# Graph kernel: a GpSimd gating product issued at another moment, and the last stage by pairs of tiles with its addition on TensorE

## The diff under test

In the edge stage the gating of a step is one product over all four row blocks and one addition, where it was four and two. It also waits until VectorE has summed the step ahead, and it now comes before the fetches of the next step, where it came behind them.

In the last stage every sub-step handles two tiles. The softmax-weighted product moves from GpSimd to VectorE. The residual addition moves from VectorE to a PSUM bank: ScalarE copies the residual rows into the bank, and TensorE adds the aggregate by a product with the identity. Statistics and normalisation read the bank. GpSimd keeps the scatter and its index copies.

In the diff, lines of context and removed lines of the last stage are left out; the removed functions stand in the kernel before.

```diff
@@ -1209,19 +1209,18 @@
 
                 def gate(u, s):
                     pool.wait_ge(u_in[s], (u - s) * 32 + 64)
+                    if after(u, 1):
+                        pool.wait_ge(u_sum, u)
                     pool.sem_inc(pool_hop, 1)
-                    for k in range(4):
-                        c = u_hc[s][:, k, 0:U].rearrange("p (t d) -> p t d", t=3)
-                        g.tensor_tensor(c, c, u_hc[s][:, k, MULT:MULT + 3].unsqueeze(2).to_broadcast([P, 3, P]),
-                                        ALU.mult).then_inc(u_scaled, 1)
-                    for h in range(2):
-                        pool.wait_ge(u_scaled, u * 4 + (2 * h + 2))
-                        pool.sem_inc(pool_hop, 1)
-                        sl = slice(2 * h, 2 * h + 2)
-                        g.tensor_tensor(u_hc[s][:, sl, P:D], u_hc[s][:, sl, P:D], u_hc[s][:, sl, D:U], ALU.add)\
-                            .then_inc(u_gated, 1)
-
-                skewed(pool, US, 2, [(fetch, 0), (gate, 1)])
+                    c = u_hc[s][:, :, 0:U].rearrange("p k (t d) -> p k t d", t=3)
+                    g.tensor_tensor(c, c, u_hc[s][:, :, MULT:MULT + 3].unsqueeze(3).to_broadcast([P, 4, 3, P]),
+                                    ALU.mult).then_inc(u_scaled, 1)
+                    pool.wait_ge(u_scaled, u + 1)
+                    pool.sem_inc(pool_hop, 1)
+                    g.tensor_tensor(u_hc[s][:, :, P:D], u_hc[s][:, :, P:D], u_hc[s][:, :, D:U], ALU.add)\
+                        .then_inc(u_gated, 1)
+
+                skewed(pool, US, 2, [(gate, 1), (fetch, 0)])
 
             @block.sync
             def _(sp):
@@ -1320,7 +1319,7 @@
                 v = nc.vector
 
                 def stat(u, s):
-                    dve.wait_ge(u_gated, u * 2 + 2)
+                    dve.wait_ge(u_gated, u + 1)
                     if after(u, 2):
                         dve.wait_ge(v_x, u * 4 - 4)
                     dve.sem_inc(dve_hop, 1)
@@ -1511,10 +1510,9 @@
...
+        SP2 = SL // 2
...
+        Z0 = 3
...
@@ -1524,12 +1522,11 @@
...
+        er = [tmp(f"er{s}", [P, 2, 2 * D]) for s in range(SP2)]
+        val = [tmp(f"val{s}", [P, 2, D]) for s in range(SP2)]
+        agg = [tmp(f"agg{s}", [P, 2, D]) for s in range(SP2)]
+        zo = [tmp(f"zo{s}", [P, 2, D]) for s in range(SP2)]
+        pick = [tmp(f"pick{b}", [P, P]) for b in range(4)]
...
@@ -1543,7 +1540,8 @@
...
+        er_in = [sem(f"er_in{s}") for s in range(SP2)]
+        z_opened, z_seeded = sem("z_opened"), sem("z_seeded")
...
@@ -1551,14 +1549,14 @@
...
+                def load(u, s):
+                    if after(u, SP2):
+                        sp.wait_ge(z_seeded, u - (SP2 - 1))
+                        sp.wait_ge(val_ready, u - (SP2 - 1))
+                    sp.dma_start(er[s][:, :, :], edge_tab[bass.ds(u * 2, 2)].rearrange("b p d -> p b d"))\
+                        .then_inc(er_in[s], 16)
+
+                skewed(sp, ET // 2, SP2, [(load, 0)])
...
@@ -1569,19 +1567,6 @@
...
@@ -1597,10 +1582,10 @@
...
+                                         in_=zo[q % SL // 2][:, q % 2, :], in_offset=None, bounds_check=last,
...
+                skewed(pool, ET, IDX, [(put, 2), (index, 0)])
...
@@ -1615,27 +1600,36 @@
...
+                def seed(u, s):
+                    act.wait_ge(er_in[s], (u - s) * 4 + 16)
+                    if after(u, SP2):
+                        act.wait_ge(zo_ready, u * 2 - 6)
+                    elif u == 0:
+                        act.wait_ge(z_opened, 1)
+                    a.activation(bank[Z0 + s][:, :].rearrange("p (b d) -> p b d", b=2), er[s][:, :, 0:D], ACT.Copy)\
+                        .then_inc(z_seeded, 1)
+
+                def choose(u, s):
+                    if after(u, 2):
+                        act.wait_ge(head_used, u * 2 - 2)
+                    for k in range(2):
+                        a.activation(pick[s % 2 * 2 + k][:, :], ident[:, :], ACT.Copy,
+                                     scale=head_end[:, bass.ds(u * 2 + k, 1)]).then_inc(pick_ready, 1)
+
+                def root(u, s):
+                    act.wait_ge(zvar, u + 1)
+                    a.activation(z_d[:, 2 * s:2 * s + 2], z_v[:, 2 * s:2 * s + 2], ACT.Sqrt).then_inc(zsd, 1)
+
+                def norm(u, s):
+                    act.wait_ge(znb, u + 1)
+                    for k in range(2):
+                        q = 2 * s + k
+                        if after(u, SP2):
+                            act.wait_ge(zo_out[q], (u - s) * 4 + IN0[q])
+                        a.activation(zo[s][:, k, :], bank[Z0 + s][:, k * D:(k + 1) * D], ACT.Identity,
+                                     bias=z_b[:, q:q + 1], scale=z_r[:, q:q + 1]).then_inc(zo_ready, 1)
+
+                skewed(act, ET // 2, SP2, [(root, 2), (seed, 0), (choose, 0), (norm, 3)])
...
@@ -1681,7 +1675,7 @@
...
+                st.done(v.memset(agg[SP2 - 1][:, 1, :], 0.0))
...
@@ -1691,59 +1685,63 @@
...
+                dve.wait_ge(den_ready, 1)
+
+                def weigh(u, s):
+                    dve.wait_ge(er_in[s], (u - s) * 4 + 16)
+                    if after(u, SP2):
+                        dve.wait_ge(agg_ready, u * 2 - 6)
...
+                    v.tensor_tensor(val[s][:, :, :].rearrange("p b (h f) -> p b h f", h=HEADS),
+                                    er[s][:, :, D:2 * D].rearrange("p b (h f) -> p b h f", h=HEADS),
+                                    wgt[:, bass.ds(u * 2, 2), :].unsqueeze(3).to_broadcast([P, 2, HEADS, FEAT]),
+                                    ALU.mult).then_inc(val_ready, 1)
+
+                def add(u, s):
+                    dve.wait_ge(val_ready, u + 1)
+                    if after(u, SP2):
+                        dve.wait_ge(z_ready, u - (SP2 - 1))
+                        dve.wait_ge(head_used, u * 2 - 6)
+                    for k in range(2):
+                        last_ = agg[s][:, 0, :] if k else agg[(s - 1) % SP2][:, 1, :]
+                        if k or after(u, 1):
+                            dve.wait_ge(agg_ready, u * 2 + k)
+                        v.scalar_tensor_tensor(out=agg[s][:, k, :], in0=last_, scalar=same[:, bass.ds(u * 2 + k, 1)],
+                                               in1=val[s][:, k, :], op0=ALU.mult, op1=ALU.add).then_inc(agg_ready, 1)
+
+                def stat(u, s):
+                    dve.wait_ge(z_ready, u + 1)
+                    for k in range(2):
+                        v.bn_stats(z_st[:, 2 * s + k, :], bank[Z0 + s][:, k * D:(k + 1) * D]).then_inc(zst, 1)
+
+                def aggr(u, s):
+                    dve.wait_ge(zst, u * 2 + 2)
+                    dve.sem_inc(dve_hop, 1)
+                    for k in range(2):
+                        v.bn_aggr(z_mv[:, 2 * s + k, :], z_st[:, 2 * s + k, :]).then_inc(zmv, 1)
+
+                def variance(u, s):
+                    dve.wait_ge(zmv, u * 2 + 2)
+                    v.tensor_scalar(z_v[:, 2 * s:2 * s + 2], z_mv[:, 2 * s:2 * s + 2, 1], EPS, None, ALU.add)\
+                        .then_inc(zvar, 1)
+
+                def scale(u, s):
+                    dve.wait_ge(zsd, u + 1)
+                    if after(u, SP2):
+                        dve.wait_ge(zo_ready, u * 2 - 6)
+                    v.reciprocal(z_r[:, 2 * s:2 * s + 2], z_d[:, 2 * s:2 * s + 2]).then_inc(zr, 1)
+
+                def shift(u, s):
+                    dve.wait_ge(zr, u + 1)
+                    v.scalar_tensor_tensor(out=z_b[:, 2 * s:2 * s + 2], in0=z_mv[:, 2 * s:2 * s + 2, 0], scalar=-1.0,
+                                           in1=z_r[:, 2 * s:2 * s + 2], op0=ALU.mult, op1=ALU.mult).then_inc(znb, 1)
+
+                skewed(dve, ET // 2, SP2, [(stat, 2), (weigh, 0), (aggr, 2), (scale, 3), (add, 0), (variance, 2),
+                                           (shift, 3)])
...
+                                agg[LASTQ // 2][:, LASTQ % 2, :].rearrange("p (h f) -> p h f", h=HEADS),
...
@@ -1778,14 +1776,25 @@
...
+                for s in range(SP2):
+                    ins = t_.matmul(bank[Z0 + s][:, :], ident[:, :], bias_all[:, :], start=True, stop=True)
+                ins.then_inc(z_opened, 1)
+
+                def join(u, s):
+                    pe.wait_ge(z_seeded, u + 1)
+                    pe.wait_ge(agg_ready, u * 2 + 2)
+                    t_.matmul(bank[Z0 + s][:, :], ident[:, :], agg[s][:, :, :].rearrange("p b d -> p (b d)"),
+                              start=False, stop=True, skip_group_check=True).then_inc(z_ready, 1)
+
+                def heads(u, s):
+                    for k in range(2):
+                        pe.wait_ge(pick_ready, u * 2 + (k + 1))
+                        t_.matmul(bank[0][:, 0:D], pick[s % 2 * 2 + k][:, :], agg[s][:, k, :],
+                                  start=k == 0 and not after(u, 1),
+                                  stop=k == 1 and isinstance(u, int) and u == ET // 2 - 1,
+                                  skip_group_check=True).then_inc(head_used, 1)
+
```

(28 more changed lines are left out.)

## The program it belongs to

```python
edge_index = jnp.stack([src, dst])
x = _layernorm(x + _L0_gnn_ref(x, edge_index, node_vec, ...), axis=-1)
x = _layernorm(x + _L1_gnn_ref(x, edge_index, edge_weight, ...), axis=-1)

# inside _L0_gnn_ref
gate = jax.nn.sigmoid(gate_weight * delta_agg + gate_bias)[:, None]
return (1.0 - gate) * h_mean + gate * h_concat

# inside _L1_gnn_ref, for each head
feats = jnp.maximum(x @ w1 + bb1, 0.0) @ w2 + bb2
x_cat = jnp.concatenate([feats[row], feats[col], elem[:, None]], axis=1)
hid = jnp.maximum(x_cat @ a1 + aab1, 0.0)
e1 = jax.nn.leaky_relu((hid @ a2 + aab2)[:, 0], negative_slope=0.2)
w = jnp.exp(e1 - jnp.max(e1))
pooled = jax.ops.segment_sum(w[:, None] * feats[col], row, num_segments=n)
row_sum = jax.ops.segment_sum(w, row, num_segments=n) + 1e-10
return pooled / row_sum[:, None]
```

## Where the time went without the edit

| | |
|---|---|
| time, median of 3 | 3916.24 us (3916.19 to 3917.66) |
| profiled execution | 3894.69 us, its span 3893.0 us |
| PE, DVE, ACT, POOL busy, of the span | 82%, 78%, 47%, 52% |
| 1900 to 3400 us, inside the edge stage | 76 of the 98 steps; PE busy 375, 371 and 357 us in the three stretches of 400 us to 3100, and 284 us in the last 300 us |
| the same, DVE busy | 361, 357, 351 us, and 267 us in the last 300 us; granted clock 1.00 to 0.99 |
| 3500 to 3600 us, inside the last stage | 49 of the 196 tiles; PE 54.0, DVE 86.6, ACT 44.0, POOL 85.1 us busy; granted clock 0.52, DMA 180 GB/s |

### Its profile

One profiled execution on the slowest core, in us unless ns is written; L12 is line 12 of the kernel. 1 busy time (PEld: TensorE's weight loads), 2 busy tenths in 40 slices (PEclk: granted clock), 3 DMA queues, 4 the chain that ended last, 5 costly groups with the idle time before them and its releaser, 6 DMA issues. The chain is left out here.

```text
span 3893.0 us, 67970 instructions
## 1 busy us (share of the span) xinstructions
PE 3210.5 (82%) x15697; PEld 2179.4 (56%) x15697; DVE 3037.6 (78%) x9258; ACT 1841.6 (47%) x4352; POOL 2006.0 (52%) x2419
## 2 busy tenths in 40 slices
PE   5998879858888867898899999988888999945554
PEld 3455546535555535666677777766666677722222
DVE  5999978754333346888889999988888899868887
ACT  3666657645555543444444444444444444424443
POOL 0026656657777745434444444444344344228887
PEclk9999999979999988999999999999999999965555
DMA  6887878735555553322333333333223333126664
GB/s 194 315 299 254 275 243 292 241 108 193 175 181 178 178 181 114 108 98 98 106 108 108 108 110 111 109 101 108 96 98 108 99 116 108 59 79 179 180 178 134
DMA packets 290692, 596.16 MB, mean 153 GB/s; under 512 B 43006, under 2 KB 200490, under 8 KB 290630
## 3 DMA queue, kind: packets, MB, share of 16 engines
q1 hardware_dynamic: 214518, 362.52, 28.4%
q0 software_dynamic: 75744, 232.45, 18.3%
q10 hardware_dynamic: 368, 0.52, 0.0%
HBM read 287.39 MB, written 322.05 MB: 157 GB/s over the span
## 5 line engine op out<-in xcount | busy, mean ns | idle before, releaser
L1027 PE MATMUL bank<-w_node,xT 128*128 128x384 f32 x1564 | 603.8, 510 | 93.4 <-ACT bank L615 92.4
L1439 PE MATMUL bank<-xh,w1h 128*128 128x512 f32 x1568 | 540.9, 426 | 71.4 <-DVE hidT L1350 59.7
L1269 ACT ACTIVATE hidT<-bank,b1c 128x512 f32<-128x512 f32 x392 | 268.1, 684 | 539.8 <-PE bank L1439 539.7
L1439 PE MATMUL bank<-xh,w1l 128*128 128x512 f32 x1568 | 495.2, 397 | 0.0
L1439 PE MATMUL bank<-xl,w1h 128*128 128x512 f32 x1568 | 492.7, 395 | 0.0
L1199 POOL COPY u_idx<-idx_s 128x8 int32 (+1 forms) x98 | 18.5, 188 | 899.9 <-issue 442.0
L1027 PEld LDWEIGHTS bank<-w_node,xT 128*128 128x128 f32 x1564 | 286.7, 197 | 263.9 <-ACT bank L615 118.0
L1453 PE MATMUL bank<-hidT,w2f 128*64 128x256 f32 x3136 | 383.3, 386 | 41.7 <-ACT hidT L1269 33.2
L1350 DVE TENSOR_SCALAR hidT<-bank,b1c 128x512 f32<-128x512 f32 x392 | 293.1, 748 | 134.0 <-PE bank L1439 132.5
L1784 PE MATMUL bank<-agg,pick 128*128 128x256 f32 x392 | 217.4, 683 | 215.9 <-ACT pick L1621 133.2
L615 ACT ACTIVATE bank<-bias_all 128x512 f32<-128x512 f32 x391 | 235.0, 601 | 276.8 <-DVE H L725 269.4
(11 more groups left out here) (269 smaller groups left out, 6924.3 us busy)
## 6 DMA issues: line engine op xcount, KB each, us to landing
hc_tab<-H SPq DMA_DIRECT2D x78, 960.0 KB
hc_tab<-zero_row SPq DMA_DIRECT2D x26, 2880.0 KB
er<-edge_tab SPq DMA_DIRECT2D x196, 256.0 KB, 2.9
X<-in_x SPq DMA_DIRECT2D x78, 640.0 KB, 4.6
out_x<-O SPq DMA_DIRECT2D x78, 640.0 KB
edge_tab<-u_x SPq DMA_DIRECT2D x98, 256.0 KB, 2.2
edge_tab<-feat SPq DMA_DIRECT2D x98, 256.0 KB, 2.2
u_hc<-hc_tab,u_idx POOLq DMA_INDIRECT x392, 4.4
```

The source lines that it names most:

```text
L1027: ins = t_.matmul(p[:, 0:384], xT[i % XR][:, c * P:(c + 1) * P], w_node[:, c, :], start=False, stop=c == 1, skip_group_check=True)
L1269: a.activation(hidT[m][:, :], bank[2 + m % 2][:, :], ACT.Relu, bias=b1c[:, m:m + 1])\
L1439: ins = t_.matmul(bank[2 + m % 2][:, :], w[:, c, m * P:(m + 1) * P], xx[s][:, c, :], start=n == 0, stop=n == 5)
```

## A guess before measuring

The prediction took TensorE to bound the edge stage, and VectorE and GpSimd to pace the last stage. It took 78 us and 42 us off 3916 us, giving 3796 us, with 8 chances in 10 for 3745 to 3855 us.

## Measured

New time over old: 0.9143, so faster.

The changed kernel takes 3582.08 us (median of 10, 3577.83 to 3587.31) against 3916.95 us (median of 10, 3888.93 to 3937.14). The ratio is 0.9143, 95% interval 0.9123 to 0.9163.

A forecast was written before the change was run, and what follows sets the result against it.

The forecast's parts named there:

- The blocking in the edge stage: Edge stage: GpSimd's four gating products (3.17 us) block a 4-element VectorE operation, 3.50 us there against 1.53 us on average.
- The size of the edge stage's term: Edge stage: moving the product behind VectorE's sum saves 0.8 us in each of 98 steps, 78 us.
- TensorE as the new limit at 3.6 to 4.0 us a pair: Last stage: at half clock with doubled columns TensorE becomes the limit unless the clock rises; 3.65 us taken, saving 42 us.
- VectorE at 3.4 to 3.6 us a pair: Last stage: VectorE's sum per pair after losing one addition, gaining a 0.8 us product and making small operations once a pair.
- what paced it before: Last stage before the change: VectorE and GpSimd pace it together at 2.04 us a tile, 4.08 us a pair.

## Afterwards

### Why the prediction was wrong

The direction was right, with both stages shorter. The size was not: 120 us less was forecast and 335 us was measured. Both stages gave far more than their term.

**The main cause.** GpSimd's elementwise work had paced both stages, through VectorE in one and directly in the other. In the edge stage the gating product held up VectorE operations in the middle of its order, TensorE stood idle for 8.0% of the time, and it is idle for 0.0% since the product comes right behind VectorE's sum. That stage is 178.9 us shorter. Putting the gating back to its old moment alone costs 135 us. In the last stage GpSimd had a product and a scatter for every tile, and now has the scatters alone; with the addition gone from VectorE too, a pair of tiles takes 2.70 instead of 4.08 us. That stage is 131.3 us shorter. Putting its product back on GpSimd alone costs 82 us, putting the addition back on VectorE alone 47 us.

**The blocking in the edge stage: right.** The prediction read a 3.50 us operation of 4 elements beside GpSimd's four products as blocking. With the gating put back at its old moment alone, the same operation is held for 3.10 us and the kernel takes 3717 us, 135 us more than the changed one. With four products at the new moment it takes 3584 us, so it is the moment that counts. Putting one instruction for four saved 48 us of the edge stage at the old moment, where the hold is shorter by 0.4 to 0.5 us a step, and nothing at the new one.

The operations that were held, before and after, are `u_nb`, the score sums `ajunk` and the variance operation. The first two read two tensors in SBUF, the third one small SBUF tensor with a constant. The statistics, the relus, the low parts and the score bias, which read PSUM or one SBUF tensor, ran beside the product undisturbed. The Trainium skill says this in its page "SBUF — State Buffer", section "Who interferes with whom": VectorE and GpSimd share a port pair by an exclusive lock, and a VectorE instruction takes part if it has two SBUF inputs or runs in a mode with two ports. The traces agree for the two operations with two SBUF inputs. The variance operation, 939 ns against 214 ns, fits only if it ran in a mode with two ports, and no row shows an operation's mode. It also differed in how long it was held: beside four products in a row it got in after the third, where `u_nb` was held to the end of the fourth. Why is open.

**The size of the edge stage's term: the first step that failed.** The prediction counted TensorE's waits behind two releasers, VectorE's relu and ScalarE's bank seeds, 0.93 us a step, took 0.8 us of them and came to 78 us, where 178.9 us was measured. It put the rest of TensorE's idle time at nothing, without a reason. This row of the kernel before, 1900 to 3400 us, holds that rest:

```profile
L1453 PE MATMUL bank<-hidT,w2f 128*64 128x256 f32 x2432 | 297.6, 386 | 40.8 <-ACT hidT L1269 33.2 <-issue 7.6
```

Its 33.2 us are 40 waits behind ScalarE's relu, and they had the same cause. The steps of the kernel before are of two kinds: 53 of the 97 take 20.7 to 20.9 us, nearly all with the product upon `u_nb`, and 39 take 18.9 us, with the product upon the score sums. The timeline of a step of the second kind:

```profile
2209.53 3.17 POOL L1215 TENSOR_TENSOR u_hc<-u_hc 128x384 f32<-128x384 f32 x4
...
2211.30 1.65 DVE L1383 SCALAR_TENSOR_TENSOR ajunk<-att,a2b 128x129 f32<-128x129 f32 x1
...
2212.88 0.89 DVE L1383 SCALAR_TENSOR_TENSOR ajunk<-att,a2b 128x129 f32<-128x129 f32 x1
...
2213.70 0.81 DVE L1383 SCALAR_TENSOR_TENSOR ajunk<-att,a2b 128x129 f32<-128x129 f32 x1
...
2214.44 0.28 DVE L1383 SCALAR_TENSOR_TENSOR ajunk<-att,a2b 128x129 f32<-128x129 f32 x1
```

The first score sum takes 1.65 us, and the next two, held by GpSimd's two additions, 0.89 and 0.81 us, where an undisturbed one takes 0.28 us. In these steps TensorE waits for the relu behind the score sums, by some 0.8 us a step. So the whole idle time of TensorE could be won: 95.7 us of 1200 is 1.6 us in a mean step of 19.9 us, and the step fell by 1.9 us, to 18.0. The other 0.3 us is TensorE's own busy time of a step, 18.3 us before and 18.0 us after. Why that fell is not shown.

A further reading shows how little slack there is. With the product ahead of the fetches but without its wait for the sum, one score sum was held for 0.9 us and the kernel took 3654 us, 72 us more than the changed one. VectorE is idle for 186 of 1200 us in that kernel, yet that did not cover the hold.

**The last stage, TensorE as the new limit at 3.6 to 4.0 us a pair: wrong, the second step that failed.** The prediction took 3.65 us a pair and so 42 us, because it counted TensorE's work at half clock and only mentioned that the clock might rise. The pair takes 2.70 us, and 131.3 us was measured. The clock is granted in full from about 3300 us on, and there TensorE is busy 73 of 100 us. It had been at 0.52 while TensorE was busy for 54 of 100 us at half speed. With the columns doubled the clock was granted in full, so the price at the low level did not apply. The Trainium skill's page "TensorE: Matmul & The Clock Gate", section "What's actually happening", calls the low clock the default state that activity releases; this trace agrees, 0.52 before and 1.00 after. The higher clock alone made nothing faster, though. With an extra product a tile in the kernel before, the clock rose to 0.91 and the time stayed the same (ratio 1.0007). With the addition back on VectorE, the clock fell to 0.50 and the stage still ran at VectorE's pace. But for the changed kernel the rise was a condition. Its TensorE work is 2.0 us a pair at full clock (73.41 us for 37 pairs), which makes an estimated 4.0 us at half clock, as the prediction priced it, and that would have been the limit.

**The last stage, VectorE at 3.4 to 3.6 us a pair: wrong too, too high by 0.8 us or more.** Even without TensorE's limit the prediction would have been far off. VectorE of the changed kernel, one pair in the timeline:

```profile
3402.19 0.16 DVE L1725 TENSOR_SCALAR z_v<-z_mv 128x2 f32<-128x2 f32 x1
3402.26 0.15 DVE L1736 SCALAR_TENSOR_TENSOR z_b<-z_mv,z_r 128x2 f32<-128x2 f32 x1
3402.33 0.76 DVE L1715 BATCH_NORM_STATS2 z_st<-bank 128x6 f32<-128x256 f32 x2
...
3403.00 0.68 DVE L1695 TENSOR_TENSOR val<-er,wgt 128x512 f32<-128x512 f32 x1
...
3403.59 0.24 DVE L1721 BATCH_NORM_AGGREGATE z_mv<-z_st 128x2 f32<-128x6 f32 x2
...
3403.75 0.13 DVE L1732 RECIPROCAL z_r<-z_d 128x2 f32<-128x2 f32 x1
3403.80 1.10 DVE L1709 SCALAR_TENSOR_TENSOR agg<-agg,same,val 128x256 f32<-128x256 f32 x2
...
3404.82 0.20 DVE L1725 TENSOR_SCALAR z_v<-z_mv 128x2 f32<-128x2 f32 x1
```

From variance to variance it is 2.63 us. The printed durations of the seven rows ahead of the last add up to 3.2 us, since each operation begins some 0.08 us before the one ahead of it is printed as done. A small operation of 0.15 us takes 0.07 us of the engine's time. That overlap is 0.6 us a pair. The rest is smaller: the product measured 0.67 us where 0.8 was estimated, and two of the three small operations, 420 and 363 ns on average before, now take 179 and 150 ns. The prediction does not show how it added up its 3.4 to 3.6 us, so the shares stay open. The Trainium skill's page "Perfetto Trace Analysis", section "Optimizing Scalar/DVE Operations", says that about half of the overhead in a profiled latency overlaps with the next instruction; the timeline shows that overlap.

**The last stage, what paced it before: half right.** The prediction named VectorE and GpSimd together. VectorE was busy for 86.6 of 100 us, so it had room. GpSimd had a product of 0.71 us, a scatter of 1.02 us and a gap of 0.17 us ahead of the scatter for every tile, which makes 1.90 of the tile's 2.04 us. From 3490 to 3860 us, 157 of its 181 gaps behind a product were that short, so it waited for others only now and then. The experiments fit: with the product back on GpSimd a pair costs 3.51 us with VectorE at 59%, and the kernel 3664 us, 82 us more. With the addition back on VectorE a pair costs 3.18 us with VectorE at 96%, and the kernel 3629 us, 47 us more. Each of the two moves is worth what its engine would be over 2.70 us, and neither alone gives the whole. After the change GpSimd still sets the pace: two scatters with their gaps of 0.3 us and its share of the index copies make the 2.70 us, and 155 of 156 of its gaps between scatters are at their shortest. VectorE, busy for 95 of 100 us, comes right behind it.

**What stays open.** Why TensorE's own busy time of an edge step fell by 0.3 us, and why the variance operation gets in between two products and `u_nb` does not. The new moment has two parts, the wait for the sum and the place ahead of the fetches; only the wait was taken away alone. Pairing and the addition in the bank were not parted in the last stage.

### What to carry to other kernels

When a VectorE operation of a few elements takes microseconds, look at what GpSimd runs beside it. Then place GpSimd's elementwise work, by a semaphore, beside VectorE operations that the trace shows undisturbed by it, here the statistics and those that read PSUM. Count all idle time of the engine that waits in the end, not only the part with the obvious releaser, and look at single steps of each kind before a part is put at nothing. Price a crowded engine from start to start in the timeline and not by summed means, look for the pacing engine where all gaps are at their shortest, and price TensorE at the clock that its new load will be granted.

### What the runs showed of the hardware

- Four GpSimd products in a row, with no wait between them, held one VectorE operation with two SBUF inputs for all of their 3.17 us (3.50 us printed). A `TENSOR_SCALAR` of 4 elements with one SBUF input that met the third of such four got in as the third ended, 0.60 us printed, in 92 of 92 steps. Between GpSimd's two additions VectorE got one score sum in (0.89 and then 0.81 us).
- One GpSimd product over 1536 elements a partition takes 2.76 us, four over 384 take 3.17 us.
- A scatter begins 0.30 us after the end of another scatter, and 0.17 us after the end of a product; a product begins 0.02 to 0.03 us after the end of a scatter. The scatters' own mean was 1016 ns with VectorE 87% busy and 1017 ns with it 95% busy.
- One kernel, without any change of its work, ran steps of 20.7 and of 18.9 us in long rows, and it kept each kind for 12 to 29 steps. After the change all steps but the first few took 17.9 to 18.1 us.
